# Layer 2: y summed over directions in PSUM and copied by ScalarE, seven state buffers, 11 of 32 weighings on GpSimd; layer 1: the two transform directions as separate steps

### What does this kernel compute?

```python
# layer 1
fty = rfft(xt, axis=-1); f1 = einsum('bixy,ioy->boxy', fty[..., :16], cw1); xy = irfft(f1)
ftx = rfft(xt, axis=-2); f2 = einsum('bixy,iox->boxy', ftx[:, :, :16], cw2); xx = irfft(f2)
h = xx + xy                       # then two dense layers and a layer norm
...
# layer 2
xs = stack([x0, x1, x0[..., ::-1], x1[..., ::-1]], axis=1)       # four directions
def step(h, inp):
    dt_l, u_l, B_l, C_l = inp
    h = h * exp(dt_l * A) + (dt_l * u_l) * B_l                   # 16 states of each channel
    y = einsum('bkdn,bkn->bkd', h, C_l)
    return h, y
ys = scan(step) + Ds * xs
y = ys[:, 0] + ys[:, 2][..., ::-1] + transposed(ys[:, 1] + ys[:, 3][..., ::-1])
```

### What was edited?

In layer 2 the output of a group is completed in PSUM: after the fifth unit of a group TensorE adds, by one more product for each half, D u (a diagonal matrix times u) in the first direction, and the former y (the identity times y) in the others. ScalarE then copies the two banks to SBUF in the third unit of the next group; VectorE no longer takes y. There are seven buffers Q and not six, and GpSimd weighs 11 units of 32 and not 12. Small steps of the next group (softplus, the logarithm's correction, the sums of dt) come a unit later than before. In layer 1 the odd turned tiles are copied by ScalarE and the even ones by VectorE; the mixing of the first direction stands between the forward transforms of the second, and the inverse of the first between the mixings of the second.

```diff
-POOL_STATES = (1, 3, 6, 8, 11, 13)
+POOL_STATES = (1, 4, 7, 9, 11, 13, 17, 20, 23, 26, 29)
...
+        QLAST = sb("QLAST", 2 * NT)
+        DIAG = sb("DIAG", 2 * P)
...
-                s.Q = [take(w) for _ in range(6)]
+                s.Q = [take(w) for _ in range(6)] + [QLAST[:, :]]
...
-                return u % SN in s.pool
+                return u % (2 * SN) in s.pool
...
-                    if u >= 6:
-                        e.wait_ge(S.summed, u - 5)
+                    if u >= 7:
+                        e.wait_ge(S.summed, u - 6)
...
# TensorE, layer 1 (turn, spectrum, mix, turn_back, inverse: the steps as before, as functions)
                 for x in range(2):
...
                     for g in range(NCH):
+                        turn(x, g)
+                        if x or g:
+                            spectrum(x - (g == 0), (g - 1) % NCH)
+                        if x and g >= 4:
+                            mix(0, g - 4)
+                spectrum(1, NCH - 1)
+                for q in range(4):
+                    turn_back(0, q)
+                for q in range(4):
+                    mix(1, q)
+                    for j in (2 * q, 2 * q + 1):
+                        inverse(0, j)
+                for q in range(4):
+                    turn_back(1, q)
+                for j in range(NCH):
+                    inverse(1, j)
...
# TensorE, layer 2
                     for h in range(2):
-                        r = mm(bank(h), EYE, S.Q[u % 6][:, ch(h)], n == 0, n == SN - 1)
+                        r = mm(bank(h), EYE, S.Q[u % 7][:, ch(h)], n == 0, n == SN - 1)
                     r.then_inc(S.summed, 1)
+                    if n == 4:
+                        for h in range(2):
+                            o = S.like(bank(h), g)[:, 0]
+                            if g < NCH:
+                                mm(o, DIAG[:, ch(h, P)], S.cols(BIG1, g)[:, h], False, False)
+                            else:
+                                mm(o, EYE, S.cols(BIG2, g)[:, h], False, False)
...
# ScalarE, layer 1
+                def copy_turned(x, g):
+                    e.wait_ge(f_trans, NCH * x + g + 1)
+                    act(XT[1], bank(1), ACT.Copy).then_inc(f_transc[1], 1)
...
# ScalarE, layer 2
+                def take_y(g):
+                    e.wait_ge(S.summed, SN * (g + 1))
+                    ps = PS[:, 0:2, :]
+                    if g // NCH % 2:
+                        ps = ps.rearrange("p d (w h) -> p d w h", h=HW)
+                    act(S.cols(BIG2, g), ps, ACT.Copy).then_inc(S.y_taken, 1)
...
+                    if n == 2 and g:
+                        take_y(g - 1)
                     if g + 1 < KDIR * NCH:
-                        if n in (0, 2):
-                            softplus2(g + 1, 0, 1 + n // 2)
-                        if n in (4, 5, 7):
-                            softplus2(g + 1, 1, (n - 3) // 2)
-                        if n in (9, 10):
-                            copy_dt2(g + 1, n - 9)
+                        if n in (0, 3):
+                            softplus2(g + 1, 0, 1 + n // 3)
+                        if n in (5, 6, 8):
+                            softplus2(g + 1, 1, (n - 4) // 2)
+                        if n in (9, 11):
+                            copy_dt2(g + 1, (n - 9) // 2)
...
# VectorE, layer 1
-                        V.tensor_copy(XT[g % 2], bank(g % 2)).then_inc(f_transc, 1)
+                    for g in range(0, NCH, 2):
+                        e.wait_ge(f_trans, NCH * x + g + 1)
+                        V.tensor_copy(XT[0], bank(0)).then_inc(f_transc[0], 1)
...
# VectorE, layer 2
-                def take_y(g):
-                    e.wait_ge(S.summed, SN * (g + 1))
-                    y = S.cols(BIG2, g)
-                    if g < NCH:
-                        x = S.cols(BIG1, g)
-                        for h in range(2):
-                            r = V.scalar_tensor_tensor(y[:, h], x[:, h], vec[f"Dt{h}"], bank(h), MUL, ADD)
-                        r.then_inc(S.y_taken, 1)
-                    else:
...
-                        V.tensor_tensor(y, y, ps, ADD).then_inc(S.y_taken, 1)
...
-                    if n == 1 and g:
-                        take_y(g - 1)
```

More of the change, by code:

```diff
@@ L409, in program @@
         t_rstd = sample_sem("t_rstd"); t_norm = sample_sem("t_norm"); x_added = sample_sem("x_added")
-        f_trans = sample_sem("f_trans"); f_transc = sample_sem("f_transc"); f_spec = sample_sem("f_spec")
+        f_trans = sample_sem("f_trans"); f_transc = [sample_sem("f_transc_dve"), sample_sem("f_transc_act")]; f_spec = sample_sem("f_spec")
         f_specn = sample_sem("f_specn"); f_specp = sample_sem("f_specp"); f_mix = sample_sem("f_mix")
@@ L482, in _ @@
             past_layer1 = [k_proj, k_copied, k_max, k_shift, k_exp, qv_proj, v_copied, q_shifted, q_exp, q_norm, kT_made,
-                           kT_copied, qT_made, qT_copied, ctx_made, ctx_masked, m2_made, m2_ready, f_trans, f_transc,
+                           kT_copied, qT_made, qT_copied, ctx_made, ctx_masked, m2_made, m2_ready, f_trans, *f_transc,
                            f_spec, f_specn, f_specp, f_mix, f_mixc, f_mixT, f_mixTc, f_inv, f_sum, h_proj, h_reluA,
@@ L588, in make_drive @@
                     e.wait_ge(S.b_loaded[u // 2 % 4], S.loads(u))
-                    if u >= 6:
-                        e.wait_ge(S.summed, u - 5)
-                    nc.gpsimd.tensor_tensor(S.both(S.Q[u % 6]), S.both(S.DU[u // SN % 2]),
+                    if u >= 7:
+                        e.wait_ge(S.summed, u - 6)
+                    nc.gpsimd.tensor_tensor(S.both(S.Q[u % 7]), S.both(S.DU[u // SN % 2]),
                                             S.wide(S.BW, u).unsqueeze(1).to_broadcast([P, 2, NT]),
@@ L600, in weigh @@
                     e.wait_ge(S.c_loaded[u // 2 % 4], S.loads(u))
-                    q = S.both(S.Q[u % 6])
+                    q = S.both(S.Q[u % 7])
                     nc.gpsimd.tensor_tensor(q, q, S.wide(S.CW, u).unsqueeze(1).to_broadcast([P, 2, NT]),
@@ L777, in block1 @@
                 e.wait_ge(spec_loaded, 32)
-                for x in range(2):
[L779 to L792, removed]
-                    for g in range(NCH):
[L795 to L838, removed]
+                def turn(x, g):
+                    if NCH * x + g >= 2:
+                        e.wait_ge(f_transc[g % 2], NCH // 2 * x + g // 2)
+                    if x or g >= NCH // 2:
+                        e.wait_ge(xn_ready, 4)
+                    for i in range(4):
+                        t = 4 * g + i
+                        tile = XNF[:, ch(t, P)] if x == 0 else XNF[:, t:L:HW // 2]
+                        r = nc.tensor.transpose(bank(g % 2)[:, ch(i, P)], tile, EYE)
+                    r.then_inc(f_trans, 1)
@@ new lines, in spectrum @@
+                def spectrum(x, g):
+                    c = NCH * x + g
+                    e.wait_ge(f_transc[g % 2], NCH // 2 * x + g // 2 + 1)
+                    if c // 2 >= 2 and g % 2 == 0:
+                        e.wait_ge(f_specn, c // 2 - 1)
+                        e.wait_ge(f_specp, 2 * (c // 2 - 1))
+                    for i in range(4):
+                        r = mm(bank(2 + (g // 2) % 2)[:, 256 * (g % 2) + 64 * i:256 * (g % 2) + 64 * (i + 1)],
+                               XT[g % 2][:, ch(i, P)], cst["fw" if x == 0 else "fh"])
+                    if g % 2:
+                        r.then_inc(f_spec, 1)
@@ new lines, in mix @@
+                def mix(x, q):
+                    c = 4 * x + q
+                    e.wait_ge(f_specn, 4 * x + 4)
+                    e.wait_ge(f_specp, 2 * (4 * x + 4))
+                    if c >= 2:
+                        e.wait_ge(f_mixc, c - 1)
+                    for i in range(4):
+                        y = 4 * q + i
+                        o = bank(4 + q % 2)[:, ch(i, P)]
+                        mm(o, SPEC[:, x, y, 0, :], S1[x][:, y, 1:3, :].rearrange("p b m -> p (b m)"), True, False)
+                        r = mm(o, SPEC[:, x, y, 1, :], S1[x][:, y, 0:2, :].rearrange("p b m -> p (b m)"), False, True)
+                    r.then_inc(f_mix, 1)
@@ new lines, in turn_back, with inverse @@
+                def turn_back(x, q):
+                    c = 4 * x + q
+                    e.wait_ge(f_mixc, 4 * x + 4)
+                    if c >= 2:
+                        e.wait_ge(f_mixTc, c - 1)
+                    for i in range(4):
+                        r = nc.tensor.transpose(bank(q % 2)[:, ch(i, P)], FS[x][:, ch(4 * q + i, P)], EYE)
+                    r.then_inc(f_mixT, 1)
+                def inverse(x, j):
+                    c = NCH * x + j
+                    e.wait_ge(f_mixTc, 4 * x + j // 2 + 1)
+                    if c >= 2:
+                        e.wait_ge(f_sum, c - 1)
+                    for i in range(2):
+                        r = mm(bank(2 + j % 2)[:, 256 * i:256 * (i + 1)], FT[x][:, ch(2 * j + i, P)], cst["fi"])
```

(91 more changed lines are left out.)

### What does the profiler show before the change?

One profiled execution on the slowest core, in us unless ns is written; L12 is line 12 of the kernel. 1 busy time (PEld: TensorE's weight loads), 2 busy tenths in 40 slices (PEclk: granted clock), 3 DMA queues, 4 the chain that ended last, 5 costly groups with the idle time before them and its releaser, 6 DMA issues.

```text
span 38090.8 us, 294154 instructions
## 1 busy us (share of the span) xinstructions
PE 29865.5 (78%) x65636; PEld 12028.2 (32%) x65636; DVE 33067.7 (87%) x25553; ACT 23151.8 (61%) x47189; POOL 29783.4 (78%) x13754
## 2 busy tenths in 40 slices
PE   7787777877778777787777877778777787777877
PEld 3232232322323223232232322323223232232322
DVE  8979889798897988979889798897988979889798
ACT  5656656566565665656656566565665656656566
POOL 6949869498694986949869498694986949869497
PEclk9999999999999999999999999999999999999999
DMA  3424434244342443424434243342443424434243
GB/s 114 156 96 156 141 112 156 97 155 140 114 155 96 155 140 113 155 97 156 139 115 155 96 155 138 113 155 96 155 140 114 155 97 156 139 114 157 96 155 138
DMA packets 1387446, 5030.42 MB, mean 132 GB/s; under 512 B 164272, under 2 KB 165816, under 8 KB 1381440
## 3 DMA queue, kind: packets, MB, share of 16 engines
q1 hardware_dynamic: 1385536, 5010.20, 38.2%
HBM read 4938.25 MB, written 71.30 MB: 132 GB/s over the span
## 4 chain that ended last, share of the span: by engine, by line
PE 31%; DVE 29%; issue 15%; POOL 15%; ACT 6%; DMA 2%; DVEq 0%; SPq 0%; POOLq 0%; ACTq 0%
PE PS L702 31%; DVE PS L1724 14%; POOL WORK L602 8%; POOL WORK L591 6%; DVE WORK L1724 5%; DVE WORK L1731 2%; ACT WORK L1123 2%; ACT PS L1123 1%; DMA CWIDE<-xbc_rows 1%; DVE PS L1687 1%; ACT BIG L1123 1%; DVE PS L1821 1%; POOL WORK L581 1%; DVE WORK L1821 0%; DVE BIG L1789 0%
## 5 line engine op out<-in xcount | busy, mean ns | idle before, releaser
L702 PE MATMUL PS<-WORK,CST 128*128 128x512 f32 x40192 | 20844.0, 663 | 6514.0 <-POOL WORK L602 4888.3
L591 POOL TENSOR_TENSOR WORK<-WORK,XN 128x1024 f32<-128x1024 f32 x8192 | 19093.3, 2362 | 251.1 <-ACT BIG L1123 250.2
L702 PEld LDWEIGHTS PS<-WORK,CST 128*128 128x128 f32 x40192 | 7968.7, 209 | 19388.7 <-issue 11086.4
L1123 ACT ACTIVATE PS<-WORK,AN 128x512 f32<-128x512 f32 x17408 | 11309.8, 679 | 1487.0 <-DVE WORK L1731 754.5
L1724 DVE TENSOR_TENSOR_SCAN PS<-PS,HST,WORK 128x1024 f32<-128x1024 f32 x4480 | 10500.9, 2344 | 79.8 <-ACT PS L1123 78.2
L1724 DVE TENSOR_TENSOR_SCAN WORK<-PS,HST,WORK 128x1024 f32<-128x1024 f32 x2688 | 6296.3, 2342 | 32.3 <-ACT PS L1123 32.3
L602 POOL TENSOR_TENSOR WORK<-WORK 128x1024 f32<-128x1024 f32 x2048 | 4824.5, 2356 | 189.4 <-DVE WORK L1724 133.4
L1123 ACT ACTIVATE HST<-PS 128x2 f32<-128x2 f32 x5152 | 853.2, 166 | 5381.1 <-DVE WORK L1731 4946.4
L1123 ACT ACTIVATE WORK<-HST,WORK,AT 128x1 f32<-128x1 f32 x7168 | 2702.9, 377 | 2161.2 <-POOL WORK L591 2141.7
L1731 DVE TENSOR_TENSOR WORK<-PS,CWIDE 128x1024 f32<-128x1024 f32 x3072 | 3763.0, 1225 | 106.1
L672 POOL MEMSET XN<- 128x66 f32 x32 | 4.9, 153 | 4047.1 <-DVE SM L1579 3880.3
(11 more groups left out here) (168 smaller groups left out, 25177.5 us busy)
## 6 DMA issues: line engine op xcount, KB each, us to landing
XN<-xbc_rows SPq DMA_DIRECT2D x4096, 512.0 KB, 3.7
WORK<-xbc_rows SPq DMA_DIRECT2D x2816, 512.0 KB, 3.7
CWIDE<-xbc_rows SPq DMA_DIRECT2D x2304, 512.0 KB, 3.9
BIG<-in_spec_dram SPq DMA_DIRECT2D x32, 2048.0 KB, 11.9
X<-in_x_dram SPq DMA_DIRECT2D x68, 512.0 KB, 4.3
xbc_rows<-WORK SPq DMA_DIRECT2D x512, 64.0 KB, 3.4
out_dram<-X SPq DMA_DIRECT2D x64, 512.0 KB, 4.0
xbc_rows<-WORK SPq DMA_DIRECT2D x128, 32.0 KB, 1.6
```

Source lines behind the costliest of these rows:

```text
L591: nc.gpsimd.tensor_tensor(S.both(S.Q[u % 6]), S.both(S.DU[u // SN % 2]), S.wide(S.BW, u).unsqueeze(1).to_broadcast([P, 2, NT]), MUL).then_ ...
L702: return nc.tensor.matmul(o, w, r, start=start, stop=stop)
L1123: return nc.scalar.activation(o, i, f, **k)
```

### How long did it take before?

| | before |
|---|---|
| time, median of 3 (lowest to highest), us | 38082.81 (38068.7 to 38085.36) |
| profiled execution: time, span, us | 38092.58, 38090.8 |
| VectorE busy | 33067.7 us, 87% |
| GpSimd busy | 29783.4 us, 78% |
| TensorE busy | 29865.5 us, 78% |
| ScalarE busy | 23151.8 us, 61% |
| chain that ended last | TensorE 31%, VectorE 29%, issue 15%, GpSimd 15%, ScalarE 6% |

### What did the forecast say?

The prediction took GpSimd, with VectorE close behind, to bound layer 2's scan, and VectorE's copies to pace layer 1's forward transforms. Scan 560 us plus layer 1 130 us made 690 us less: 37390 us, between 37170 and 37700.

### Did it help?

The kernel now needs 1.6% less time.

The changed kernel takes 37456.08 us (median of 4, 37453.22 to 37457.1) against 38084.08 us of the kernel before (median of 4): a ratio of 0.9835, 95% interval 0.9823 to 0.9847, or 628 us less. The profiled execution has a span of 37454.9 us (before: 38090.8).

The account below looks back on a forecast made before the run.

Parts of the forecast that it names:

- the sum: Whole run: scan of layer 2, 560 us, plus layer 1, 130 us, together 690 us less, giving 37390 us.
- its 38 us of relief: Layer 2 scan: GpSimd, the tighter engine, loses 16 weighings of an image at 2.36 us, which the scan can give.
- a gain needs work taken from both: Layer 2 scan: GpSimd and VectorE nearly full, 195.79 and 190.90 of 200 us, so both must be relieved.
- The scan term: Layer 2 scan: 35 us less of an image, 560 us of the run.
- the 3 us put down for stalls: Layer 2 scan: ScalarE's copy and the later dt steps stall a unit here and there, 3 us lost.
- 8 us of an image on layer 1: Layer 1: half the tiles to ScalarE and the hidden inverse give 8 us of an image, 130 us of the run.
- 0.69 us a tile and half of 1.03 us: Layer 1 forward transforms: VectorE's copies set the pace, 0.69 us a tile and 1.03 us of spectrum for two tiles.
- The way to the slower side: Layer 2 scan: late y copy holds decays and next first sum, 1.5 us in each of 512 groups, 38160 us; slower 0.04.

### Why was the prediction right in its time and partly wrong in its reasons?

The time was forecast at 37390 us between 37170 and 37700, and 37456 us was measured; the sum was 690 us less and 628 us came. The terms behind it were partly wrong, and that the sum came so close was luck: the scan gave 113 us more than forecast, layer 1 gave 79 us less, and a cost of 90 us that the prediction did not have came behind the scan.

The main cause of the measured gain is the scan of layer 2, which got 42.1 us of an image shorter (1730.5 to 1688.4 us, 673 us of the run), because work was taken from VectorE and from GpSimd, which wait for each other. VectorE no longer takes y: in the kernel before, that part alone made the scan 18.5 us shorter (1712.0 us) and the kernel 0.9938 of its time. With all of the change but the new share of weighings the scan took 1704.5 us, 26 us less than before, though GpSimd had as much work as ever. The last 16.1 us came with the 16 weighings of an image (11 of 32 and not 12) that GpSimd gave to VectorE.

- The prediction said that GpSimd is the tighter engine and that its 38 us of relief, with a few us of idle time, is what the scan can give. As a sum for both reliefs together this came out: GpSimd's busy time fell by 37.6 us and its idle time by 4.4 us. As a reason it failed, for GpSimd's work did not set the length by itself. Giving GpSimd its 16 weighings back in the changed kernel cost 16.1 us of an image, not 38; taking them from GpSimd in the old kernel, with VectorE still taking y, made the scan 31.8 us longer and the kernel 1.3% slower (38584 us). GpSimd weighs a state after VectorE has scanned it, and VectorE scans nothing while it takes y: before the change 30 of GpSimd's 33 us of idle time in a scan ended with a scan of VectorE. With y alone taken from VectorE, 7 us of such waits were left, and GpSimd's idle time was 16.2 us; with the seventh buffer and the later small steps besides it was 9.5 us, while its busy time stayed at 1695 to 1698 us.
- The prediction said that a gain needs work taken from both. VectorE's relief alone did give a gain, 18.5 us of the 42; but then GpSimd is full (1194 of 1200 us busy), and only its own relief gives more. GpSimd relieved alone gave a loss, for VectorE holds it up (101 us of idle time in a scan). The scan term came out at 42 us where 35 were forecast, for the 3 us put down for stalls did not show as a loss, and the idle time that went was 4.4 us.
- The prediction did not count the seventh buffer. Put into the old kernel alone it gave nothing to the scan (1730.5 us), taken out of the changed kernel it cost 7.1 us: with six buffers GpSimd's drives wait for sums when ScalarE takes y (8.2 us in 1200, and 0.1 us in the kernel before), so the buffer pays for a wait that another part of the change brings.
- The prediction put 8 us of an image on layer 1 and said that VectorE's copies set the pace of the forward transforms. About 3 us came (142.7 to 139.5 us; 141.9 to 142.9 us in the four kernels with the old layer 1, 138.7 to 140.0 us in the four with the new one). Its 0.69 us a tile and half of 1.03 us make 1.2 us, but TensorE took 1.32 us a tile already, before and after, and the copy of 0.69 us that the prediction quotes had itself waited 1.09 us for TensorE. The mixing and the inverse that were moved are TensorE's work too and stay on it. Of the 2.6 us between images with the same time (17 us) at TensorE's lower clock, 1.3 us came in the forward transforms, 1.0 us in the inverses and 0.3 us in the turning back. TensorE's recorded waits shrank by only 0.75 us of it; what made the rest was not isolated.
- The prediction missed a cost: ScalarE's copy of the last y stands ahead of the silu of z. The stretch behind the scan grew by 5.65 us of an image, 90 us of the run, and it grew likewise (82.1 us) where y in PSUM was the only change. With the last y alone left to VectorE, 3.1 us of it came back; the other half was not isolated.
- The way to the slower side supposed that ScalarE's copy comes late, holds the decays and costs the scan 1.5 us a group. The copies waited 0.0 us inside the scan, and the scan became shorter with them. A part of it did show: VectorE's waits for decays rose from 7 to 27 us in 1600. Whether they cost time was not tried; in the changed kernel GpSimd again waits 28 us of an image for VectorE's scans, so VectorE's time is not free there.

### What carries over to other kernels?

When two engines are both above 95% busy and hand work to each other, the work of one is not a bound on the gain of relieving the other: look at what the idle time of the fuller one waits for, and weigh each move with the state of both, since the same move of 16 weighings (their number and their pattern) cost 31.8 us here before the partner was relieved and gave 16.1 us after. A buffer that brings nothing alone can be worth having with a change that makes its release later. When work goes to an engine with room on average, look at the last piece of it: where a stage ends, nothing hides it.

### What did the runs show of the hardware?

Taking y in the directions that need a transposed output cost about twice as much on either engine. ScalarE's copy of 128x1024 from PSUM took 1.00 us where the positions run on in SBUF and 1.92 us where they are 64 elements apart; VectorE's addition to y took 1.22 and 2.39 us. The Trainium skill, page "SBUF — State Buffer", section "Door 1: The DMA port swizzle", says that each access which crosses to a new 16-byte line pays a penalty. The trace agrees in kind; both the read and the write of y were strided on VectorE and only the write on ScalarE.

Moving weighings between GpSimd and VectorE changed neither engine's own pace: the scan took 2.34 us and VectorE's weighing 1.225 us in every kernel, and GpSimd did 510, 510 and 516 instructions in 1181, 1184 and 1197 us of busy time (before, after, and after with 12 of 32 weighings), 2.32 us each. The Trainium skill, page "Perfetto Trace Analysis", section "Optimizing Scalar/DVE Operations", warns that moving work between the two might not help because they share an SBUF read port. No run here shows that they slow each other; whether the move helped went with which of them had room.

GpSimd's recorded duration is no measure where it runs without a pause: the drive was recorded at 2.42 us with 12 of 32 on the changed kernel and at 2.36 to 2.37 us in the other kernels, and 516 of its instructions still fitted into 1197 us. The Trainium skill, page "Perfetto Trace Analysis", section "GPSIMD Engine Instruction", advises to time it by the spacing of starts, and the traces agree.

The time for which TensorE stays at its lower clock (granted 0.5, or 1.2 GHz) at the start of layer 1 differs between images of one execution, from 7 to 37 us after the first turned tile began before and from 7 to 19 us after, mean 15.6 and 14.3 us. At that clock a tile takes 2.45 us and not 1.32. Compared among images where it lasts 17 us, the Fourier part, from the group norm's statistics to the first product of the dense layers, takes 74.5 us before and 71.9 us after. What sets the length of that stretch was not tried.
